# Matmul operands moved to 2 KB boundaries of SBUF in a minLSTM and gated FFN kernel

## The chip, the cores and the metric

The kernel runs on one NeuronCore of a Trainium2 chip. The metric is the device time of one execution in microseconds; lower is better. The kernel before was timed three times, with a median of 727.69 us.

## What is computed

The input x has 8192 tokens of 512 features in float32. It is normalised over the features (xn), and two branches are added to it. The first is a gated recurrence over all 8192 tokens:

```python
z_fast = sigmoid(xn @ W_zf + b_zf);  h_tilde_fast = xn @ W_hf + b_hf      # 512 -> 256
h_fast = parallel_scan(1.0 - z_fast, z_fast * h_tilde_fast)
z_slow = sigmoid(xn @ W_zs + b_zs);  h_tilde_slow = xn @ W_hs + b_hs      # 512 -> 256
h_slow = parallel_scan(1.0 - z_slow, z_slow * h_tilde_slow)
h_combined = concatenate([h_fast, h_slow])
attn = sigmoid(h_combined @ W_g + b_g) * h_combined                       # 512 -> 512
```

The second is a shared feed-forward part, `square(relu(xn @ Ws1)) @ Ws2` (512 to 256 to 512), and routed experts whose share is truncated to 0 unless one router logit beats the second by a wide margin. The result is x + attn + ffn.

## The kernel before

Tokens run along the free dimension, features lie on the partitions. A tile is 512 tokens (TOK), so there are 16 tiles. Each engine has an instruction stream of its own, written out by hand and tied together by semaphores; tile 0 and tile 15 are written out apart, the 14 between them in a loop of two tiles per turn.

Every float32 product is made of three matmuls in the faster float32r format. Each operand is split into a high part (what float32r keeps) and a low part (the rest), and the helper `three` issues, for each block k of 128 input features, high weight times high input, low weight times high input, and high weight times low input (line 786). The weight block, 128x128, is the operand that is loaded into TensorE ("LDWEIGHTS", PEld in the profile), the block of inputs, 128x512, is the moving one, streamed through it. In the names of the profile `pj<-xT_lo,wz_hi` is the product of moving xT_lo with weight wz_hi into a PSUM bank pj. One tile has 18 products of 128 output features: z and h for c = 0 to 3 (8 products with 12 matmuls each, moving xT_hi or xT_lo), 2 of the first FFN layer (w1, 12 each, moving xT), 4 gate products (wg, 12 each, moving h_hi or h_lo) and 4 of the second FFN layer (w2, 6 each, moving hidT_hi or hidT_lo): 192 matmuls per tile, 3072 in all. In tile 0 the first two products, and in tile 15 the last one, are done in two halves of 256 tokens, so that 30 of the 3072 become 60 of 256 columns, and 3042 of 512 columns are left.

Around TensorE, VectorE (DVE) normalises x, turns it (xn_q to xT), makes the low parts, scans, multiplies and adds; ScalarE (ACT) does the sigmoids and the high parts; GpSimd (POOL) does the inverse deviation; the DMA queue of SyncE loads x, moves the normalised tile from x_tok to xn_q in 16 transfers per tile (`move_xn`, line 250) and stores the result.

SBUF is handed out by `sb` calls, one behind another in the order in which they are written. In the built program the first of them, wz_hi, begins at byte 16512 of each partition, which is 128 bytes past a multiple of 2 KB. All weight parts are multiples of 4 KB long, so each begins 128 bytes past a multiple of 2 KB too. A weight block of 128 columns is 512 bytes long in each partition and begins 128, 640, 1152 or 1664 bytes past such a multiple (output block m = 0 to 3 of a 512-wide weight; the last runs over the 2 KB boundary). xT_hi, xT_lo, h_hi, h_lo, hidT_hi and hidT_lo stand behind the input buffers and the small statistics tensors, and each of their rows of 512 tokens (2 KB in each partition) begins 960 bytes past a multiple of 2 KB, so that every full row runs over a boundary.

Of the kernel before, what the change touches and what calls it, by code (L numbers as in the profile page):

```python
# [6 lines left out]
F32R = mybir.dt.float32r  # L7
# [5 lines left out]
P = 128  # L13
TOK = 512
# [4 lines left out]
def minlstm_gated_moe_kernel(  # L19
# [26 lines left out]
    K = D // P  # L46
    KF = F // P
# [18 lines left out]
    with ctx:  # L66
        def sb(name, shape, dt=F32):
            return ctx.enter_context(nc.sbuf_tensor(name, shape, dt))
# [4 lines left out]

        wz_hi, wz_lo = sb("wz_hi", [P, K, D], F32R), sb("wz_lo", [P, K, D], F32R)
        wh_hi, wh_lo = sb("wh_hi", [P, K, D], F32R), sb("wh_lo", [P, K, D], F32R)
        wg_hi, wg_lo = sb("wg_hi", [P, K, D], F32R), sb("wg_lo", [P, K, D], F32R)

        w1_hi, w1_lo = sb("w1_hi", [P, K, F], F32R), sb("w1_lo", [P, K, F], F32R)  # L80
        w2_hi, w2_lo = sb("w2_hi", [P, KF, D], F32R), sb("w2_lo", [P, KF, D], F32R)
        wz_in, w2_in = sb("wz_in", [P, K, D])[:, :, :], sb("w2_in", [P, KF, D])[:, :, :]
        wr_in = sb("wr_in", [P, K, NE])

# [7 lines left out]
        var_eps = sb("var_eps", [P, SB])  # L92
        minus_half = sb("minus_half", [P, SB])
        mean_rstd_all = sb("mean_rstd_all", [P, NB, 2])
        xT_hi, xT_lo = sb("xT_hi", [P, K, TOK], F32R), sb("xT_lo", [P, K, TOK], F32R)
        z = sb("z", [P, 2, TOK])
        a = sb("a", [P, 2, TOK])
        zh = sb("zh", [P, 2, TOK])
        h = sb("h", [P, K, TOK])
        h_hi, h_lo = sb("h_hi", [P, K, TOK], F32R), sb("h_lo", [P, K, TOK], F32R)  # L100
        gate = sb("gate", [P, K, TOK])
        relu = sb("relu", [P, KF, TOK])
        hid = sb("hid", [P, KF, TOK])
        hidT_hi, hidT_lo = sb("hidT_hi", [P, KF, TOK], F32R), sb("hidT_lo", [P, KF, TOK], F32R)
        y = sb("y", [P, G, P])
        yT = sb("yT", [P, 2, G, Q])

# [850 lines left out]
```

## Time and profile before

| | us |
|---|---|
| median of 3 runs (727.66 to 727.71) | 727.69 |
| the profiled execution | 727.45 |
| its span, from the first to the last instruction | 725.7 |
| TensorE busy | 715.2 |
| weight loads busy | 588.4 |
| VectorE busy | 532.1 |
| ScalarE busy | 241.0 |
| GpSimd busy | 24.2 |

The profile is of one execution. Its own time is the span and 1.75 us around it. A matmul is pipelined: the profile gives each some 390 ns from its start to its end, but the next one starts 229 ns after it, and it is this step from start to start that counts. Starts in the timeline are rounded to 10 ns, so a step is read over many matmuls. "PEclk" is the clock that TensorE was granted, as a share of 2.4 GHz.

### The profile page before, as it was taken

The numbers are of one execution on the slowest core, as the hardware profiler recorded it, in microseconds if no ns is written. First come the engines' busy times: TensorE is split into PE (matmuls) and PEld (weight loads), VectorE is DVE, ScalarE is ACT, GpSimd is POOL, SyncE is SP. The second block draws the span as 40 slices with busy tenths as digits, with TensorE's granted clock in tenths as the row PEclk, the third lists the DMA queues.
The fourth block names the chain that finished last, engine by engine and source line by source line (L and its number), as shares of the span: only waits on it lengthen the run. The fifth ranks groups of instructions, "written<-read, shape, count | busy, mean of one in ns | idle before, by whom it ended". The sixth has DMA issues, their size and how long they took to land.

```text
span 725.7 us, 9909 instructions
## 1 busy us (share of the span) xinstructions
PE 715.2 (99%) x3176; PEld 588.4 (81%) x3176; DVE 532.1 (73%) x895; ACT 241.0 (33%) x403; POOL 24.2 (3%) x38
## 2 busy tenths in 40 slices
PE   9999999999999999999999999999999999999995
PEld 8788888888888888888888888888888888888884
DVE  5898676776768668677786767767686786777666
ACT  3543323323233332423333233233333324234230
POOL 4000000000000000000000000000000000000000
PEclk9999999999999999999999999999999999999998
DMA  8825315253341634406253251533416254160502
GB/s 259 181 84 117 116 30 132 72 123 108 64 109 58 137 94 100 117 24 145 77 116 116 39 131 61 126 105 74 103 54 142 89 110 118 21 141 14 117 1 59
DMA packets 115136, 70.49 MB, mean 97 GB/s; under 512 B 7345, under 2 KB 106161, under 8 KB 115121
## 3 DMA queue, kind: packets, MB, share of 16 engines
q1 hardware_dynamic: 112432, 68.20, 38.6%
q10 hardware_dynamic: 2528, 2.10, 0.9%
q8 instruction: 8, 0.13, 0.1%
q14 instruction: 8, 0.06, 0.0%
q0 software_dynamic: 160, 0.01, 0.0%
HBM read 37.77 MB, written 16.78 MB: 75 GB/s over the span
## 4 chain that ended last, share of the span: by engine, by line
PE 95%; DVE 1%; issue 0%; DVEq 0%
PE pj L786 95%; DVE stats L452 0%; DVE h L581 0%; DVE yT L660 0%; PE tp L786 0%; DVE yT L649 0%; DVE wz_lo L513 0%; DVE y L664 0%; DVE mean_rstd L462 0%; PE tp L842 0%; DVE var_eps L464 0%; DVEq L174 0%; DVE y L652 0%; DVEq L663 0%
## 5 line engine op out<-in xcount | busy, mean ns | idle before, releaser
L568 DVE SCALAR_TENSOR_TENSOR zh<-pj,bias,z 128x512 f32<-128x512 f32 x64 | 48.0, 750 | 108.7 <-PE pj L786 96.6
L392 ACT ACTIVATE z<-pj,bias 128x512 f32<-128x512 f32 x64 | 44.0, 688 | 239.4 <-PE pj L786 237.0
L786 PE MATMUL pj<-xT_lo,wz_hi 128*128 128x512 f32 (+1 forms) x260 | 101.5, 390 | 0.0
L786 PE MATMUL pj<-xT_lo,wh_hi 128*128 128x512 f32 (+1 forms) x260 | 101.5, 390 | 0.0
L786 PE MATMUL pj<-xT_hi,wz_lo 128*128 128x512 f32 (+1 forms) x260 | 101.0, 388 | 0.0
L786 PE MATMUL pj<-xT_hi,wh_lo 128*128 128x512 f32 (+1 forms) x260 | 101.0, 388 | 0.0
L786 PE MATMUL pj<-h_lo,wg_hi 128*128 128x512 f32 x256 | 100.8, 394 | 0.0
L786 PE MATMUL pj<-xT_hi,wz_hi 128*128 128x512 f32 (+1 forms) x260 | 100.2, 386 | 0.3 <-DVE wz_lo L513 0.3
L786 PE MATMUL pj<-h_hi,wg_lo 128*128 128x512 f32 x256 | 100.3, 392 | 0.0
L786 PE MATMUL pj<-xT_hi,wh_hi 128*128 128x512 f32 (+1 forms) x260 | 100.1, 385 | 0.0
L786 PE MATMUL pj<-h_hi,wg_hi 128*128 128x512 f32 x256 | 99.5, 389 | 0.0
L426 ACT ACTIVATE gate<-pj,bias 128x512 f32<-128x512 f32 x64 | 44.0, 687 | 130.5 <-PE pj L786 130.5
L581 DVE TENSOR_TENSOR_SCAN h<-a,h,zh 128x512 f32<-128x512 f32 x60 | 76.8, 1280 | 0.5
L608 DVE TENSOR_TENSOR gate<-gate,h 128x512 f32<-128x512 f32 x64 | 43.5, 680 | 35.4 <-ACT gate L426 35.4
L786 PEld LDWEIGHTS pj<-xT_hi,wz_hi 128*128 128x128 f32 x260 | 48.8, 188 | 11.4 <-DVE wz_lo L513 0.7
L786 PEld LDWEIGHTS pj<-xT_hi,wh_lo 128*128 128x128 f32 x260 | 48.8, 188 | 11.1
L786 PEld LDWEIGHTS pj<-xT_hi,wz_lo 128*128 128x128 f32 x260 | 48.8, 188 | 10.9
L786 PEld LDWEIGHTS pj<-xT_hi,wh_hi 128*128 128x128 f32 x260 | 48.8, 188 | 10.6
L786 PEld LDWEIGHTS pj<-h_hi,wg_lo 128*128 128x128 f32 x256 | 48.0, 188 | 11.2
L786 PEld LDWEIGHTS pj<-h_hi,wg_hi 128*128 128x128 f32 x256 | 48.0, 188 | 10.8
L786 PEld LDWEIGHTS pj<-xT_lo,wh_hi 128*128 128x128 f32 x260 | 48.9, 188 | 9.4
L786 PEld LDWEIGHTS pj<-xT_lo,wz_hi 128*128 128x128 f32 x260 | 48.9, 188 | 9.4
(94 smaller groups left out, 1120.0 us busy)
## 6 DMA issues: line engine op xcount, KB each, us to landing
x_q<-in_L_attn_x_dram SPq DMA_DIRECT2D x64, 256.0 KB, 4.9
x_tok<-in_L_attn_x_dram SPq DMA_DIRECT2D x15, 1024.0 KB, 5.3
xn_q<-x_tok SPq DMA_DIRECT2D x240, 64.0 KB, 2.1
out_dram<-y SPq DMA_DIRECT2D x60, 256.0 KB, 4.1
gate<-in_L_attn_W_g_dram SPq DMA_DIRECT2D x4, 256.0 KB, 8.2
x_tok<-in_L_attn_x_dram SPq DMA_DIRECT2D x2, 256.0 KB, 3.9
x_tok<-in_L_attn_x_dram ACTq DMA_DIRECT2D x2, 256.0 KB, 4.2
hid<-in_L_ffn_Ws_dram SPq DMA_DIRECT2D x4, 128.0 KB, 5.8
```

Source lines behind the costliest of these rows:

```text
L392: act.activation(z[:, c % 2, :], u[:, :], ACT.Sigmoid, bias=bias[:, c:c + 1]).then_inc(z_a_ready, 1)
L426: act.activation(gate[:, m, :], pj_bank(GATE[m])[:, :], ACT.Sigmoid, bias=bias[:, 2 * K + m:2 * K + m + 1]).then_inc(gate_ready, 1)
L568: dve.scalar_tensor_tensor(zh[:, c % 2, :], pj_bank(Z_H + 2 * c + 1)[:, :], bias[:, K + c:K + c + 1], z[:, c % 2, :], ALU.add, ALU.mult).t ...
L581: dve.tensor_tensor_scan(h[:, c, :], a[:, c % 2, :], zh[:, c % 2, :], 0.0 if first else h[:, c, TOK - 1:TOK], ALU.mult, ALU.add).then_inc( ...
L608: dve.tensor_tensor(gate[:, m, :], gate[:, m, :], h[:, m, :], ALU.mult).then_inc(gated_ready, 1)
L786: mm = pe.matmul(dst, st, mv, start=(i == 0 and j == 0), stop=end)
```

## The change

One tensor that nothing uses, `row_start` of 1920 bytes in each partition, is put in front of the weights. The six moving operands (xT_hi, xT_lo, h_hi, h_lo, hidT_hi, hidT_lo) are handed out directly behind the weights instead of further down.

```diff
+        row_start = sb("row_start", [P, (2048 - 128) // 4])
         wz_hi, wz_lo = sb("wz_hi", [P, K, D], F32R), sb("wz_lo", [P, K, D], F32R)
...
         w2_hi, w2_lo = sb("w2_hi", [P, KF, D], F32R), sb("w2_lo", [P, KF, D], F32R)
+        xT_hi, xT_lo = sb("xT_hi", [P, K, TOK], F32R), sb("xT_lo", [P, K, TOK], F32R)
+        h_hi, h_lo = sb("h_hi", [P, K, TOK], F32R), sb("h_lo", [P, K, TOK], F32R)
+        hidT_hi, hidT_lo = sb("hidT_hi", [P, KF, TOK], F32R), sb("hidT_lo", [P, KF, TOK], F32R)
         wz_in, w2_in = sb("wz_in", [P, K, D])[:, :, :], sb("w2_in", [P, KF, D])[:, :, :]
...
-        xT_hi, xT_lo = sb("xT_hi", [P, K, TOK], F32R), sb("xT_lo", [P, K, TOK], F32R)
         z = sb("z", [P, 2, TOK])
...
         h = sb("h", [P, K, TOK])
-        h_hi, h_lo = sb("h_hi", [P, K, TOK], F32R), sb("h_lo", [P, K, TOK], F32R)
...
         hid = sb("hid", [P, KF, TOK])
-        hidT_hi, hidT_lo = sb("hidT_hi", [P, KF, TOK], F32R), sb("hidT_lo", [P, KF, TOK], F32R)
```

No instruction is added, removed or put in another place on any engine; only addresses differ. Where the tensors begin in each partition, in bytes:

| tensor | before | past a multiple of 2 KB | after | past a multiple of 2 KB |
|---|---|---|---|---|
| wz_hi (first weight) | 16512 | 128 | 18432 | 0 |
| w1_hi | 65664 | 128 | 67584 | 0 |
| w2_lo (last weight) | 77952 | 128 | 79872 | 0 |
| xT_hi | 127936 | 960 | 83968 | 0 |
| h_hi | 164800 | 960 | 100352 | 0 |
| hidT_hi | 197568 | 960 | 116736 | 0 |
| x_tok | 94464 | 256 | 137344 | 128 |
| xn_q | 110848 | 256 | 153728 | 128 |

## Rows read from the trace of the kernel before

**Rows 1.** The page: its busy line, granted clock and chain.
```profile
PE 715.2 (99%) x3176; PEld 588.4 (81%) x3176; DVE 532.1 (73%) x895; ACT 241.0 (33%) x403; POOL 24.2 (3%) x38
PEclk9999999999999999999999999999999999999998
PE 95%; DVE 1%; issue 0%; DVEq 0%
```
**Rows 2.** The chain that ended last, in order: start us, us, what.
```profile
23.54 0.60 DVE wz_lo L513
24.15 0.04 issue
24.19 676.00 PE pj L786 x2952
700.19 0.22 PE tp L842 x2
700.41 16.02 PE pj L786 x72
716.43 0.72 PE tp L786 x6
...
719.84 0.43 DVE y L664
```
**Rows 3.** Timeline, TensorE, first matmul of successive products: start us, us, line, operands.
```profile
364.93 0.39 PE L786 MATMUL pj<-xT_hi,wz_hi 128*128 128x512 f32 x1
...
381.41 0.39 PE L786 MATMUL pj<-xT_hi,wz_hi 128*128 128x512 f32 x1
...
384.16 0.39 PE L786 MATMUL pj<-xT_hi,wh_hi 128*128 128x512 f32 x1
...
386.91 0.39 PE L786 MATMUL pj<-xT_hi,w_hi 128*128 128x512 f32 x1
...
392.40 0.39 PE L786 MATMUL pj<-h_hi,wg_hi 128*128 128x512 f32 x1
...
397.89 0.39 PE L786 MATMUL pj<-hidT_hi,w_hi 128*128 128x512 f32 x1
...
399.27 0.39 PE L786 MATMUL pj<-h_hi,wg_hi 128*128 128x512 f32 x1
...
408.88 0.39 PE L786 MATMUL pj<-xT_hi,wz_hi 128*128 128x512 f32 x1
```
**Rows 4.** Stretches of 44 us: length, busy and instructions per engine, PEclk, DMA.
```profile
106.00:150.00 44.00, 44.00 (x193) 36.08 (x193) 32.40 (x54) 14.43 (x24) 1.01 (x1) 1.00 0.39 96
...
670.00:714.00 44.00, 44.00 (x194) 35.73 (x194) 29.19 (x46) 12.76 (x21) 0.00 (x0) 1.00 0.22 49
```
**Rows 5.** Timeline, TensorE, the 256-column matmuls in tile 0 and tile 15.
```profile
12.75 0.28 PE L786 MATMUL pj<-xT_hi,wz_lo 128*128 128x256 f32 x1
...
13.93 0.28 PE L786 MATMUL pj<-xT_lo,wz_hi 128*128 128x256 f32 x1
...
14.28 0.28 PE L786 MATMUL pj<-xT_hi,wh_lo 128*128 128x256 f32 x1
...
18.13 0.28 PE L786 MATMUL pj<-xT_lo,wh_hi 128*128 128x256 f32 x1
...
715.68 0.28 PE L786 MATMUL pj<-hidT_hi,w_lo 128*128 128x256 f32 x1
...
716.86 0.28 PE L786 MATMUL tp<-hidT_lo,w_hi 128*128 128x256 f32 x1
```
**Rows 6.** Groups by line and shape: count, busy us, mean ns, idle before.
```profile
L786 PE MATMUL pj<-h_lo,wg_hi 128*128 128x512 f32 x256 | 100.8, 394 | 0.0
L786 PE MATMUL pj<-h_hi,wg_lo 128*128 128x512 f32 x256 | 100.3, 392 | 0.0
L786 PE MATMUL pj<-h_hi,wg_hi 128*128 128x512 f32 x256 | 99.5, 389 | 0.0
...
L786 PEld LDWEIGHTS pj<-h_lo,wg_hi 128*128 128x128 f32 x256 | 48.1, 188 | 9.7
```
**Rows 7.** Timeline of the queue of SyncE: the move to xn_q and the next load.
```profile
380.58 10.36 SPq L250 DMA_DIRECT2D xn_q<-x_tok  x16
392.60 0.39 SPq L255 DMA_DIRECT2D x_tok<-in_L_attn_x_dram  x1
```
**Rows 8.** Timeline of VectorE in the same tile.
```profile
393.84 0.70 DVE L481 STREAM_TRANSPOSE xT<-xn_q 128x512 f32<-128x512 f32 x1
...
407.86 0.68 DVE L486 TENSOR_TENSOR xT_lo<-xT,xT_hi 128x512 fp32r<-128x512 f32 x1
```
**Rows 9.** Transfers from x_tok to xn_q: from issue to landing.
```profile
DMA to landing us min/median/max: 2.0/2.1/3.2
```

## The prediction, before the changed kernel was run

> **What bounds the kernel now.** I read the page's busy line first: TensorE is busy for 99% of the span, at full granted clock (2.4 GHz), and the chain that ended last is TensorE for 95% [rows 1]. The chain in order of time says what a change would have to touch. From 24.19 us on, 2952 matmuls of line 786 follow one another for 676.00 us, without a wait that the chain would show; 0.22 us go to a small sum, then 72 and 6 more matmuls take 16.02 and 0.72 us, and from 717.15 us on some 8.5 us are the last turning, adding and storing [rows 2]. With the first 24.19 us that is 24.19 + 676.00 + 0.22 + 16.02 + 0.72 + 8.5 = 725.65, the span of 725.7 us; 1.75 us around it make the profiled execution's own 727.45 us, and the median of the runs is 0.24 us above that. So the time is a number of matmuls times a step: 676.00 / 2952 = 229.0 ns. Anything that leaves this step alone can move only the first 24 and the last 9 us.
>
> **What the step depends on.** At 2.4 GHz, one column per cycle, 512 columns are 213.3 ns, so 15.7 ns of each step are something else. The question is whether addresses are in it. The trace of before has a good deal of variety in addresses, and I looked for a step that follows it.
>
> Weights. The block of output features m = 0 lies inside a 2 KB stretch, that of m = 3 runs over its end. The z product of m = 0 starts at 364.93 and that of m = 3 at 381.41, six products later: 16.48 / 72 = 228.9 ns for the lot. The z product of m = 3 alone, 381.41 to 384.16, is 2.75 us or 229.2 ns per matmul, and the h product of m = 3, 384.16 to 386.91, the same [rows 3]. A run over the boundary costs a weight load nothing that shows in the step.
>
> Moving operands. xT, h and hidT lie at three very different places, and the products with xT (384.16 to 386.91, 12 matmuls), with h (392.40 to 397.89, two products, 5.49 / 24 = 228.8 ns) and with hidT (397.89 to 399.27, 6 matmuls, 230 ns with the rounding) have one step [rows 3]. But all three have the same 960 bytes past a multiple of 2 KB, so full rows can't tell whether running over a boundary costs something. The halves can: a half row of 256 tokens is 1 KB, the first half lies from byte 960 to 1984 of its stretch, inside, and the second runs over the end. In tile 15, six matmuls take the first half and six the second, and from 715.68 to 716.86 they are 10 steps in 1.18 us, 118 ns, first and second half alike. In tile 0 the first twelve go from 12.75 to 13.93, again 118 ns, with a first half; the next 35, with first halves and second halves, go from 14.28 to 18.13, 34 steps in 3.85 us, 113.2 ns [rows 5]. There are two paces for one shape, but they do not go with the boundary: a first half is seen at either pace, and so is a second half.
>
> Company. If the extra 15.7 ns were other engines or transfers at the same SBUF, they would grow with them. From 106 to 150 us VectorE is busy for 32.40 us and the DMA share is 0.39, from 670 to 714 us it is 29.19 us and 0.22, and there are 193 and 194 matmuls in 44 us [rows 4]. The step is the same.
>
> **The change part by part.** It removes and adds no instruction on any engine, and moves none: the only terms are the step, and the transfers and vector operations whose operands have new addresses.
>
> The step: 3042 matmuls of 512 columns. Every address pattern that the trace has leaves it at 229.0 ns, so I take a change of 0. The bounds are the nearest rows. Below: the fast pace of the 256-column matmuls, 113.2 ns, is 106.7 ns of columns and 6.5 ns besides; the same 6.5 ns beside 213.3 make 219.8, 9.2 ns less than 229.0, or 3042 x 9.2 = 28.0 us. Above: the mirror of it, 28.0 us more. Between them are three kinds of matmul that the profile keeps apart, whose durations are 389, 392 and 394 ns [rows 6]: were all like the shortest, (3 + 5) / 3 = 2.7 ns and 8.1 us would go; were all like the longest, (5 + 2) / 3 = 2.3 ns and 7.1 us would be added.
>
> What the chip's notes say of it: the Trainium skill, "TensorE: Matmul & The Clock Gate", section "Wait — 56ns, not 53.3ns?", gives 215.7 ns as the start-to-start step of warm back-to-back matmuls of 512 columns. The trace differs, with 229.0 ns. If the 13.3 ns between them were the misaligned operands and nothing else, that page's figure would make the sum 40.5 us smaller, some 687.2 us by an estimate from it.
>
> Weight loads: 188 ns each against a step of 229, with 9.7 us idle before 256 of them, 38 ns each [rows 6]. They are hidden under the running matmul, and would show only if one grew by more than some 40 ns. I take 0.
>
> Transfers: x_tok and xn_q go from 256 to 128 bytes past a multiple of 2 KB. The 16 moves of a tile leave from 380.58 on and have landed when the queue's next load goes out, at 392.60 [rows 7]; VectorE first needs them at 393.84 [rows 8], 1.24 us later. Its last low part for the next tile ends at 408.54, and the matmul that needs it (k = 3, nine steps behind the 408.88 of [rows 3]) starts at 410.94, which is another 2.4 us. So a move may be later by 1.2 us with no effect on VectorE and by some 3.6 us with none on TensorE; one takes 2.1 us from issue to landing, 3.2 at most [rows 9]. I take 0. If the cover were gone, each us more would come 15 times, 15 us in all.
> A rule speaks against the change here: the Trainium skill, "DMA: Bandwidth & Descriptors", section "How a descriptor splits into AXI transactions", says that a piece which doesn't start on a multiple of 256 bytes costs an extra partial transfer; x_tok and xn_q did start on one, and now don't. By that rule a 512-byte piece would take about a quarter longer by an estimate, half a microsecond on 2.1: the slack above holds it, and the sum stays the same. No row of before shows such a piece.
>
> The first 24.19 us: the same operations, with DMAs into other addresses. At most the wait at its end, some 0.5 us in which TensorE stood for wz_lo [rows 2], can vanish, and a landing can be 1.1 us later (3.2 against 2.1) [rows 9]. So -0.6 to +1.1 us, and I take 0.
>
> The sum: 727.45 + 0, and with the 0.24 us to the median **727.7 us**, by itself from 727.1 to 728.8.
>
> **The rivals.** A, no change: as above. For it is that nothing in the trace follows an address or a neighbour; against it, that no full row has been seen that starts on a 2 KB boundary, and that 15.7 ns per step have no owner.
> B, the fast pace: matmuls of one shape are seen at 113.2 and at 118 ns, so there is something by which TensorE streams slower than it can, and the full rows are all on the slow side. If aligned rows bring all to the fast one, 28.0 us go: 699.7 us, with the rounding 698.5 to 702. Against it, the same addresses were seen at both paces, which makes it a matter of how a run of matmuls was entered.
> B', more of the excess goes than the fast pace lacks, at most all 15.7 ns: 3042 x 15.7 = 47.8 us, 679.9 us. It has B's evidence against it, and also that not even the fast pace of the rows reaches so low. The skill's page named above would put it at 687.2 us by an estimate.
> C, partly better: the three kinds of matmul all become like the shortest, 719.6 us.
> D, partly worse: they all become like the longest, 734.8 us.
> E, slower by neighbourhood: weights and moving operands are now side by side (w2_lo ends where xT_hi begins), and TensorE reads both at once. If loads and moving rows get into each other's way, the step grows; it decides from a load that is some 40 ns longer than the 188 of now. At the mirror price of 28.0 us it gives 755.7 us. Against it: wz_hi and xT_hi are 109 KB apart and w1_hi and xT_hi 61 KB, and the products of both have the same 2.75 us for 12 matmuls or 5.49 for 24 (386.91 to 392.40) [rows 3]; how near they lie has not mattered over that distance, though nothing is as near now as after.
> F, the moves to xn_q come later than the 3.6 us of slack: VectorE's turning of tile t + 1 becomes what ends last, and TensorE waits at each tile. At 1 us each, 15 times, 742.7 us. It decides from landings above 5.7 us, and the longest now is 3.2.
> That the change doesn't do what it says is excluded: the addresses of the built program begin on multiples of 2 KB.
>
> **How the numbers follow.** About 0.2%, some 1.5 us, is what a measurement of this kernel can tell from no change. A 0.70; B 0.12; B' 0.02; C 0.05; D 0.05; E 0.04; F 0.02. Faster are B, B' and C, 0.19; the same is A, 0.70; slower are D, E and F, 0.11. The likeliest is A, and its time is the forecast. Its own range has 0.70, too little for 8 in 10; the next case by weight is B, and with C, which lies between, the range from 698.5 to 728.8 holds 0.87. B' below it and D to F above, 0.13 together, are left out.
>
> **What would show it.** If A is right, the profile after has the long piece of the chain at 676 us within half a microsecond, 229.0 ns per matmul, product starts 2.75 us apart, and the durations 389, 392 and 394 ns as before. B shows as a step of about 220 ns and a long piece of about 649 us; then some wait that is hidden now may come up behind it, since VectorE has 32.40 of 44 us of work per tile [rows 4]. C and D show in the durations. E shows in loads longer than 188 ns, or in a step that differs between w1 (nearer to xT) and wz (further from it). F shows as idle time of TensorE before the first z product of each tile, and as a longer landing of xn_q. What would make the prediction wrong is a cost that hangs on something that does not vary in the trace. The moving rows of before all begin 960 or 1984 bytes past a multiple of 2 KB, both 64 past a multiple of 128, and the weight blocks all begin 128 past a multiple of 512; if the step depends on where a row begins within a stretch of 128 or 512 bytes, nothing here could have told it.

## The result: 0.9% faster, and where the time went

The changed kernel took a median of 721.3 us (721.21 to 721.36, 4 runs) against 727.69 us (4 runs of the kernel before beside them): a ratio of 0.9912, with a 95% interval from 0.9895 to 0.9929. The profiled execution took 721.33 us, its span is 719.5 us, against 727.45 and 725.7 before.

The page of the kernel after, the same three lines as [rows 1]:

```profile
PE 708.8 (99%) x3176; PEld 588.3 (82%) x3176; DVE 532.2 (74%) x895; ACT 241.0 (33%) x403; POOL 24.2 (3%) x38
PEclk9999999999999999999999999999999999999998
PE 95%; DVE 1%; issue 0%; DVEq 0%
```

TensorE's busy time went from 715.2 to 708.8 us, all other engines stayed where they were to 0.1 us. The chain that ended last, in order of time (start us, us, what), for [rows 2]:

```profile
23.85 0.60 DVE wz_lo L514
24.45 0.04 issue
24.49 669.52 PE pj L787 x2952
694.02 0.22 PE tp L843 x2
694.23 15.90 PE pj L787 x72
710.13 0.73 PE tp L787 x6
...
713.54 0.42 DVE y L665
```

The long piece has the same 2952 matmuls and is 6.48 us shorter: 669.52 / 2952 = 226.8 ns from start to start instead of 229.0. The 72 behind it give another 0.12 us. Against that the long piece starts 0.30 us later, at 24.49 us. Together that is 6.3 us, against the 6.2 us by which the span is shorter. The chain has the same pieces as before. The groups by line and shape show that it is the matmuls themselves (count, busy us, mean ns, idle before):

```profile
L787 PE MATMUL pj<-h_hi,wg_hi 128*128 128x512 f32 x256 | 99.7, 389 | 0.0
L787 PE MATMUL pj<-h_hi,wg_lo 128*128 128x512 f32 x256 | 99.6, 389 | 0.0
L787 PE MATMUL pj<-h_lo,wg_hi 128*128 128x512 f32 x256 | 99.6, 389 | 0.0
...
L787 PEld LDWEIGHTS pj<-h_lo,wg_hi 128*128 128x128 f32 x256 | 48.1, 188 | 10.0
```

In [rows 6] the three kinds had 389, 392 and 394 ns, now all have 389; the weight loads have their 188 ns as before. In the 14 tiles of the loop the steps were 225.8, 229.2 and 231.7 ns in turn, 228.9 on average, and are an even 226.7 ns now. A matmul's duration in the profile is its step and some 162 ns of pipeline, so in these two kernels the durations can be read as steps: 388 is 225.8, 389 is 226.7, 392 is 229, 394 is 231.7.

The 256-column matmuls went the other way. Timeline of TensorE after, the two ends of the first stretch in tile 0, to compare with [rows 5]:

```profile
13.02 0.28 PE L787 MATMUL pj<-xT_lo,wz_hi 128*128 128x256 f32 x1
...
18.42 0.28 PE L787 MATMUL pj<-xT_lo,wh_hi 128*128 128x256 f32 x1
```

These are 45 steps in 5.40 us, 120.0 ns each, where there had been 113.2 and 118. The 256-column matmuls of tile 0 begin 0.15 us later than before (12.70 against 12.55) and the last of them 0.29 us later (18.42 against 18.13), so that their steps make up about half of the 0.30 us by which the long piece starts later. VectorE's first multiplication (`zh`) waits for the last of them, and starts 0.30 us later too (18.83 against 18.53). Where the first 0.15 us come from is open.

### The profile page after: what moved, and what is told of

Same layout as the page of the kernel before. It is cut to its first block, busy times and chain, and to the rows that moved or that the text cites. A ratio compares the mean times of both kernels' runs of the same rounds, so it can differ in the third digit from the quotient of the medians.

```text
span 719.5 us, 9909 instructions
## 1 busy us (share of the span) xinstructions
PE 708.8 (99%) x3176; PEld 588.3 (82%) x3176; DVE 532.2 (74%) x895; ACT 241.0 (33%) x403; POOL 24.2 (3%) x38
## 4 chain that ended last, share of the span: by engine, by line
PE 95%; DVE 1%; issue 0%; DVEq 0%
PE pj L787 95%; DVE stats L453 0%; DVE h L582 0%; DVE yT L661 0%; PE tp L787 0%; DVE yT L650 0%; DVE wz_lo L514 0%; DVE y L665 0%; DVE mean_rstd L463 0%; PE tp L843 0%; DVE var_eps L465 0%; DVEq L175 0%; DVE y L653 0%; DVEq L664 0%
## 5 line engine op out<-in xcount | busy, mean ns | idle before, releaser
L787 PEld LDWEIGHTS pj<-h_lo,wg_hi 128*128 128x128 f32 x256 | 48.1, 188 | 10.0
```

Source lines behind the costliest of these rows:

```text
L787: mm = pe.matmul(dst, st, mv, start=(i == 0 and j == 0), stop=end)
```

## The experiments

In all of them the instructions and the order are the same; only addresses differ. The word distance below means: from where a weight block begins to where a moving row begins, in bytes. Since rows and blocks lie at multiples of 512 bytes within their tensors, all pairs of a kernel have one distance within 512 bytes, unless a kernel below gives its tensors different ones. Before, it is 960 - 128 = 832, and after 0.

### Undoing the change by halves: alignment, neighbourhood or distance

Theory A: a row that begins on a 2 KB boundary is cheaper. Theory R: only the distance counts. Theory N: the moving operands stand in a better part of SBUF behind the weights.

e1_order: the new order without the unused tensor (the diff is against the changed kernel; those that follow are against the kernel before unless they say otherwise).

```diff
-        row_start = sb("row_start", [P, (2048 - 128) // 4])
```

> The moving operands directly behind the weights as in the change, but without the unused tensor in front: weights and moving rows both begin 128 bytes past a multiple of 2 KB, so nothing is aligned, but the distance from a weight's start to a moving row's start is a multiple of 2 KB. Theory A (a full moving row that begins on a 2 KB boundary does not run over one, and that saves time): step as before, 228.9 ns, about 727.7 us. Theory R (TensorE reads weights and moving rows at once, and what counts is the distance between where the two begin, within 2 KB): step 226.7 ns, about 721.3 us. Theory N (the neighbourhood: the moving operands stand in another part of SBUF): 721.3 us too.

Measured: 721.23 us, 0.991 of the kernel before (0.9893 to 0.9926). All of the gain, with nothing aligned: weights and rows begin 128 bytes past a multiple of 2 KB. Theory A falls.

e2_pad: the unused tensor in front, the order of before.

```diff
+        row_start = sb("row_start", [P, (2048 - 128) // 4])
         wz_hi, wz_lo = sb("wz_hi", [P, K, D], F32R), sb("wz_lo", [P, K, D], F32R)
```

> Only the unused tensor of 1920 bytes in front, everything else in the order of before: weights begin on multiples of 2 KB, moving rows 832 bytes past one (960 - 128), and the distance between them within 2 KB is 832 bytes as before. Theory A for the moving rows: 727.7 us, step 228.9 ns. A for the weights (their alignment matters): about 721.3 us. Theory R: exactly as before, 727.7 us and the same three kinds of matmul with 389, 392 and 394 ns. Theory N: 727.7 us.

Measured: 727.70 us, 0.9998 (0.9989 to 1.0008). No gain. The groups of e2_pad say more than the total:

```profile
L787 PE MATMUL pj<-h_hi,wg_lo 128*128 128x512 f32 x256 | 100.8, 394 | 0.0
L787 PE MATMUL pj<-h_hi,wg_hi 128*128 128x512 f32 x256 | 100.4, 392 | 0.0
L787 PE MATMUL pj<-h_lo,wg_hi 128*128 128x512 f32 x256 | 99.4, 388 | 0.0
```

The same three durations as in [rows 6], but on other kinds: 394 has moved from the low input to the low weight. So the pattern of three never belonged to high and low parts; it is a rhythm that repeats every three matmuls. Which of them gets which place can change at fixed addresses: in the kernel before, in the last tile, behind the small sum at 700.19, the gate products have steps of 231.7, 225.8 and 229.2 ns in the order in which all tiles of the loop had 225.8, 229.2 and 231.7.

e3_mov_only: the new order, and 1920 unused bytes between w2_lo and xT_hi, so that the rows are aligned and the weights are not (against e1_order).

```diff
+        gap = sb("gap", [P, 1920 // 4])
         xT_hi, xT_lo = sb("xT_hi", [P, K, TOK], F32R), sb("xT_lo", [P, K, TOK], F32R)
```

> The moving operands behind the weights with an unused 1920 bytes between the two: weights 128 bytes past a multiple of 2 KB as before, moving rows on multiples of 2 KB, distance 1920 bytes within 2 KB. Theory A (moving rows alone decide): 721.3 us, step 226.7 ns. Theory R: neither of the two steps need come out, since the distance is a third one; a step between 220 and 232 ns, 700 to 737 us. Theory N: 721.3 us.

Measured: 738.26 us, 1.0143 (1.0126 to 1.016): slower than before, outside the 737 us that I had allowed for theory R. Its chain has

```profile
24.58 686.24 PE pj L787 x2952
```

which is 232.5 ns per matmul. The steps repeat every seven matmuls (232, 241, 232, 231, 232, 228 and 230 ns), and the weight load that starts with the one of 241 ns takes 192 ns; the others keep 187 or 188. Rows that begin on 2 KB boundaries, directly behind the weights, are the worst of these four: A and N both fall here.

e4_far: the order of before, with 1216 unused bytes ahead of xT_hi.

```diff
+        gap = sb("gap", [P, 1216 // 4])
         xT_hi, xT_lo = sb("xT_hi", [P, K, TOK], F32R), sb("xT_lo", [P, K, TOK], F32R)
```

> The order of before with an unused 1216 bytes ahead of xT_hi: weights and moving rows both begin 128 bytes past a multiple of 2 KB, and the moving operands stay where they were, 47 KB and more behind the weights. Theory R: 721.3 us, step 226.7 ns. Theory A and theory N: 727.7 us, step 228.9 ns.

Measured: 721.09 us, 0.9908 (0.9892 to 0.9925). Chain:

```profile
24.31 669.49 PE pj L787 x2952
```

All of the gain with the moving operands within 1216 bytes of where they always were and nothing aligned. Distance 0 accounts for the whole gain of the change.

### How far the distance counts

The next eight kernels give the products with xT, those with h and (in four) those with hidT a distance of their own, so that one run reads two or three. Each is one timed execution. They have the new order without the unused tensor in front, as e1_order.

```diff
+        gap_x = sb("gap_x", [P, r1 // 4])
         xT_hi, xT_lo = sb("xT_hi", [P, K, TOK], F32R), sb("xT_lo", [P, K, TOK], F32R)
+        gap_h = sb("gap_h", [P, (r2 - r1) // 4])
         h_hi, h_lo = sb("h_hi", [P, K, TOK], F32R), sb("h_lo", [P, K, TOK], F32R)
```

> The order of the change without the pad in front, and unused bytes ahead of xT_hi and of h_hi, so that the distance from a weight's start to a moving row's start is 32 bytes for the products with xT and 96 for those with h and hidT (within 2 KB; before 832, after 0). Each group shows a step of its own. Theory R-fine (the distance counts down to a few SBUF lines): both steps differ from 226.67 and 228.89 ns. Theory R-coarse (the distance counts only in pieces of 64 bytes or more): the products with xT have 226.67 ns. Total between 700 and 745 us.

> Distance 64 bytes for xT, 192 for h and hidT. The kernel before has a distance of 832, which is 320 within 512 and 64 within 256. If the distance counts within 256 bytes, the products with xT have the step of before, 228.89 ns; if it counts within 512 or more, they have another. Total between 700 and 745 us.

> Distance 256 bytes for xT, 320 for h and hidT. If it counts within 512 bytes, the products with h have the step of before (832 is 320 within 512), 228.89 ns. If within 256, those with xT have the step of after, 226.67 ns, and those with h 228.89. If within 1 KB or 2 KB, neither is known. Total between 700 and 745 us.

> Distance 128 bytes for xT, 448 for h and hidT. The kernel with only the moving rows aligned had 1920, which is 128 within 256 and 384 within 512, at a mean step of 232.4 ns. If the distance counts within 256 bytes, the products with xT have 232.4 ns here too. Total between 700 and 745 us.

Measured: 741.51, 732.77, 724.17 and 739.32 us. s3_256_320 decides the range over which the distance counts; its groups:

```profile
L788 PE MATMUL pj<-h_hi,wg_hi 128*128 128x512 f32 x256 | 100.9, 394 | 0.0
L788 PE MATMUL pj<-h_lo,wg_hi 128*128 128x512 f32 x256 | 100.4, 392 | 0.0
L788 PE MATMUL pj<-h_hi,wg_lo 128*128 128x512 f32 x256 | 99.5, 389 | 0.0
L788 PE MATMUL pj<-xT_hi,wz_hi 128*128 128x512 f32 x252 | 98.7, 392 | 0.3 <-DVE wz_lo L515 0.3
...
L788 PE MATMUL pj<-xT_hi,wh_hi 128*128 128x512 f32 x252 | 98.0, 389 | 0.0
L788 PE MATMUL pj<-xT_hi,wh_lo 128*128 128x512 f32 x252 | 98.0, 389 | 0.0
L788 PE MATMUL pj<-xT_lo,wh_hi 128*128 128x512 f32 x252 | 98.0, 389 | 0.0
```

At 256 the products of xT with wh have the even 389 ns of distance 0. Those with wz are up to 392 only because the first twelve matmuls of a tile stand behind products with hidT at the other distance: from 57.21 to 59.98 us they have 230.8 ns each, and from then on 226.7. At 320 the products with h have the three durations of before, whose 832 is 64 within 256. s2_64_192 has the step of before for xT at 64 as well (228.9 ns), and s4_128_448 has for xT at 128 the 232.4 ns and the very pattern of seven steps of e3_mov_only, whose 1920 is 128 within 256. The distance counts within 256 bytes, not within 512 or 2048. That it is the distance and not the place of the rows alone was tested at distances 0 and 64 (weights at 0 and at 128 past a multiple of 256); at all other distances the weights are at 128.

For places between these, the two parts of an operand were cut from one longer tensor at a chosen byte:

```diff
-        xT_hi, xT_lo = sb("xT_hi", [P, K, TOK], F32R), sb("xT_lo", [P, K, TOK], F32R)
+        def pair_at(name, blocks, skip):
+            n = blocks * TOK
+            both = sb(name, [P, 2 * n + 64], F32R)[:, skip // 4:skip // 4 + 2 * n]
+            return [both[:, i * n:(i + 1) * n].rearrange("p (k t) -> p k t", k=blocks) for i in range(2)]
+        xT_hi, xT_lo = pair_at("xT_parts", K, 16)
```

> Order of the change, the hi and lo part of each moving operand cut from one tensor at a chosen place. Distance from a weight's start to a moving row's start, within 256 bytes: xT 16, h 48, hidT 80. So far, within 256 bytes: 0 gives a step of 226.67 ns, 32 and 96 give 233.33, 64 gives 228.89, 128 gives 232.4, 192 gives 233.33. Theory L (it counts in SBUF lines of 16 bytes): the odd lines have steps of their own, which nothing so far tells, between 220 and 235 ns. Theory B (it counts in pieces of 32 bytes or more): xT has 226.67, h 233.33, hidT 228.89 ns.

> The same with distances of xT 112, h 144 and hidT 160 bytes within 256. Theory L: steps of their own, between 220 and 235 ns. Theory B: xT 233.33 as at 96, h 232.4 as at 128, hidT unknown. If 0 is the best place there is, no group comes below 226.67 ns, and the total lies between 721 and 742 us.

> The same with distances of xT 176, h 208 and hidT 240 bytes within 256. Theory L: steps of their own. Theory B: h 233.33 as at 192. If 0 is the best place there is, no group comes below 226.67 ns; if TensorE's fixed 6.7 ns per matmul (the fast pace of 256 columns, 113.3 ns) can be had for 512 columns too, one of these places shows 220 ns.

> Moving rows begin 4 bytes (xT) and 8 bytes (h) past distance 0, hidT at 0. Theory L (SBUF lines of 16 bytes are what counts, and the start within a line doesn't): both at 226.67 ns, 721.2 us. If a row that begins inside a line touches one line more and that costs: a step above 226.67, up to 231.67 as at 16 bytes, so up to 736 us.

Measured: 737.03, 736.89, 737.23 and 746.25 us. The mean step by distance, worked out from the starts of the matmuls in the 14 tiles of the loop, without those just behind a change of distance:

| distance within 256 bytes | step, ns | read in |
|---|---|---|
| 0 | 226.7 | the kernel after, e1, e4, s3 |
| 4 | 236.6 | q1 (xT) |
| 8 | 233.3 | q1 (h) |
| 16 | 231.7 | m1 (xT) |
| 32 | 233.3 | s1 (xT) |
| 48 | 233.2 | m1 (h) |
| 64 | 228.9 | the kernel before, e2, s2, s3 |
| 80 | 231.1 | m1 (hidT) |
| 96 | 233.3 | s1 (h) |
| 112 | 231.1 | m2 (xT) |
| 128 | 232.4 | e3, s4 (xT) |
| 144 | 233.1 | m2 (h) |
| 160 | about 234 | m2 (hidT) |
| 176 | 231.1 | m3 (xT) |
| 192 | 233.3 | s2 (h), s4 (h) |
| 208 | 234.5 | m3 (h) |

The products with hidT are 6 or 12 matmuls long, and a run needs some six to twelve matmuls to find its rhythm, so their values are rough; at 240 they were between 226 and 234 ns, depending on what ran before, and no step can be given. Of the places read, 0 is the best and no mean comes near the 220 ns of the fast pace. Theory B, that it counts in pieces of 32 bytes, falls (16 is not like 0), and so does theory L's second half: a row that begins 4 bytes past distance 0 costs the most of all, and the total of 746.25 us lies outside the 736 allowed. An even step is no sign of the best place either: at 192 the products with h have an even 233.3 ns in s4_128_448, and 231 and 236 in turn, with the same mean, in s2_64_192. The chain of q1_4_8_0:

```profile
24.52 694.11 PE pj L791 x2952
```

### Which two reads meet

A distance can work in two ways: between a matmul and its own weight, or between a matmul and the next weight, which is loaded while the row streams. With one distance for everything the two can't be told apart. In the traces the load of the next weight starts some 3 ns after a matmul starts and takes 188 ns, so it lies within that matmul's step. p1_lo_shift moved only the low weights on, by 64 bytes (against e1_order, as the two below; one timed execution each).

```diff
-        wz_hi, wz_lo = sb("wz_hi", [P, K, D], F32R), sb("wz_lo", [P, K, D], F32R)
+        wz_hi, gap_wz, wz_lo, rest_wz = sb("wz_hi", [P, K, D], F32R), sb("gap_wz", [P, 16]), sb("wz_lo", [P, K, D], F32R), sb("rest_wz", [P, 48])
```

and the same for wh, wg, w1 and w2.

> The order of the change with everything at distance 0 within 256 bytes, and then only the five low weight parts moved on by 64 bytes: distance 0 for the high weights, 192 (minus 64) for the low ones. Of three matmuls in a row (high weight with high input, low weight with high input, high weight with low input) one has the low weight. Theory N (a matmul is slowed by the load of the next weight, which reads SBUF while its own row streams): the step behind the first of the three grows, since the low weight is loaded during it; in a stable pattern steps near 233, 227, 227 ns. Theory O (a matmul is slowed by where its own weight lay): the step behind the second of the three grows: 227, 233, 227. Neither: all three grow alike, or another pattern. Total between 721 and 735 us by N and O.

Measured: 734.29 us. Groups:

```profile
L786 PE MATMUL pj<-h_hi,wg_lo 128*128 128x512 f32 x256 | 101.7, 397 | 0.0
L786 PE MATMUL pj<-h_hi,wg_hi 128*128 128x512 f32 x256 | 100.5, 392 | 0.0
...
L786 PE MATMUL pj<-h_lo,wg_hi 128*128 128x512 f32 x256 | 99.6, 389 | 0.0
```

The steps are 229.2, 235.8 and 228.3 ns in the order of the three: neither 233, 227, 227 nor 227, 233, 227. All grew, the one with the low weight most. This favours the own weight a little and settles nothing.

p2_rows_128 makes each row k of wz, wh, wg, w1, xT and h 128 bytes longer than its data. Every matmul's own pair is then at distance 0, and only the load of the next k's weight is at 128. p3_rows_128_own_128 is the same with xT and h 128 bytes further on.

```diff
+        def spaced(name, rows, n):
+            return sb(name, [P, rows, n + 32], F32R)[:, :, 0:n]
-        wz_hi, wz_lo = sb("wz_hi", [P, K, D], F32R), sb("wz_lo", [P, K, D], F32R)
+        wz_hi, wz_lo = spaced("wz_hi", K, D), spaced("wz_lo", K, D)
```

> Every row k of wz, wh, wg, w1 and of xT and h is 128 bytes longer than its data, so rows k = 0 to 3 begin 0, 128, 0, 128 past the same place within 256 bytes. A matmul's own weight and moving row are at distance 0 always; but during the last of the three matmuls of a k, the weight of the next k is loaded, at a distance of 128. The products of w2 with hidT are left at distance 0. Own-pair theory: all steps 226.67 ns, 721.2 us. Next-load theory: the products with xT and h have a step above 226.67 ns on average (one load in three at 128, which alone gives 232.4 ns; between 227.5 and 232 ns), 724 to 736 us, and w2 with hidT stays at 226.67.

> The converse: rows as in p2_rows_128, and all xT and h 128 bytes further on. A matmul's own weight and row are at distance 128 always; during the last of the three of a k the weight of the next k is loaded at distance 0, during the other two the next weight is at 128. Own-pair theory: as with everything at 128, the products with xT and h at a mean of 232.4 ns and the same pattern of seven steps (241, 232, 231, 232, 228, 230, 232). Next-load theory: another pattern, of period three, and a mean that differs from 232.4 ns.

Measured: p2_rows_128 took 730.19 us, between the two. Groups:

```profile
L789 PE MATMUL pj<-h_lo,wg_hi 128*128 128x512 f32 x256 | 101.4, 396 | 0.0
L789 PE MATMUL pj<-h_hi,wg_hi 128*128 128x512 f32 x256 | 100.6, 393 | 0.0
...
L789 PE MATMUL pj<-h_hi,wg_lo 128*128 128x512 f32 x256 | 99.7, 390 | 0.0
...
L789 PEld LDWEIGHTS pj<-xT_hi,wh_lo 128*128 128x128 f32 x260 | 49.9, 192 | 11.1
```

The third matmul, during which the next k's weight is loaded at 128, has 396 ns and a step of 232.5, the first of the next k, right behind it, has 230.9, and the second has 226.7 again. The products of w2 with hidT, which were left alone, have 226.7 but for the first matmul behind a gate product, which has the 230.9 too. With every own pair at 0 the own-pair theory had foreseen 226.7 throughout, so it falls as the only cause. The load of the next weight explains this if its effect is felt for one matmul more, as it is here, where the load that runs during that one takes 192 ns. It then explains p1 too, though there the larger growth is in the matmul after. Two confounds stay. Lengthened rows also put 128 bytes between one moving row and the next, and in p1 and p2 successive weights are no longer at distance 0 from each other (64 and 128 bytes). Neither can be all of it, since in the kernels with one distance both are at 0 and the step still differs. So of the two theories the next load is the one that can be held for all kernels as a single cause; that is an argument and not a proof, and no kernel here takes it apart from the confounds.

p3_rows_128_own_128 took 735.33 us with steps of 231.7, 232.5 and 232.5 ns. The pattern has a period of three, as the next-load theory says, and not the seven steps of the own-pair theory. But the mean of 232.2 is hardly different from the 232.4 of everything at 128, where the next-load theory had foreseen another and the own-pair theory this one. Each is half right, so it adds little.

## Why the prediction was wrong, point by point

**What bounds the kernel** was right: a number of matmuls times a step. All of the gain is in that step, and the parts beside it moved by 0.3 us, inside the -0.6 to +1.1 allowed for the opening. About half of that came from the 256-column matmuls, for which the prediction had no term.

**What the step depends on** is the step that failed. The prediction went through every variety of address that the trace of before has (blocks m = 0 to 3, the places of xT, h and hidT, first and second halves) and found one step for all. The reading was right and the conclusion, a change of 0 in the step, was not: it measured 2.2 ns less, 228.9 to 226.7, or 6.7 us over 3042 matmuls. Those addresses differ by multiples of 256 bytes from each other, so the quantity that decides, the distance within 256 bytes, was 64 in every single matmul. The list of what would make the forecast wrong says almost this (the rows are all 64 past a multiple of 128, the weights 128 past one of 512), but it names no price, and all cases in which the kernel becomes faster have 0.19 together, against 0.70 for no change. The range of 698.5 to 728.8 us does hold the 721.3, but by luck: it reaches so low only for rival B, which did not happen, and the forecast's own 727.1 to 728.8 does not hold it. "Nothing in the trace varies it" was taken for "it has no effect".

**The three durations of 389, 392 and 394 ns** were taken for a property of the three kinds of matmul. e2_pad, and the last tile of the kernel before, show that they are a rhythm. They were a sign in the trace that something periodic lengthens the steps.

**The two paces of the 256-column matmuls** were rightly put down to something other than the 2 KB boundary, and wrongly used to size rival B. Its 219.8 ns was never seen; no distance gave less than 226.7.

**The rivals.** What happened comes nearest to rival C, that all kinds become like the shortest, which had no mechanism and 0.05, so that its nearness is partly luck. Its 719.6 us is 1.7 us from the measured 721.3: the durations of [rows 6] gave 2.7 ns, and the step fell by 2.2, because 389 is a mean that takes in the last tile, with a matmul of 502 ns behind the small sum and 15 of 394 ns (the others have 388, a step of 225.8), and all went to 389, not to 388. The rest of the difference, 0.3 us, is the later opening. Rival E had the right pair of operands, the weights and the moving rows, and the wrong kind of nearness: not how many kilobytes they are apart, but where they begin within 256 bytes. It also looked for longer loads, and in this change the loads kept their 188 ns. At other distances some grow by 4 ns, for instance one in seven in e3_mov_only and one in three in p2_rows_128. e3_mov_only shows that another choice of addresses would have cost 1.4%.

**The step of the page in B'** was not reached. The Trainium skill, "TensorE: Matmul & The Clock Gate", section "Wait — 56ns, not 53.3ns?", gives 215.7 ns; the 226.7 ns of these runs are still 11 ns above, and nothing here tells what those are.

**The transfers** were rightly costed at 0. The queue of SyncE and VectorE in the kernel after, for [rows 7] and [rows 8]:

```profile
377.55 10.36 SPq L251 DMA_DIRECT2D xn_q<-x_tok  x16
389.56 0.39 SPq L256 DMA_DIRECT2D x_tok<-in_L_attn_x_dram  x1
```

```profile
390.65 0.70 DVE L482 STREAM_TRANSPOSE xT<-xn_q 128x512 f32<-128x512 f32 x1
```

The moves take the same 10.36 us to issue, and 1.09 us are left between the next load and VectorE's first turning, where there had been 1.24. From issue to landing it is

```profile
DMA to landing us min/median/max: 2.0/2.1/2.9
```

as in [rows 9]. The quarter more that the prediction estimated from the Trainium skill ("DMA: Bandwidth & Descriptors", section "How a descriptor splits into AXI transactions") for pieces off a multiple of 256 bytes doesn't show in the landing of these.

## What to carry to other kernels

Where TensorE is the bound and its matmuls stream 4-byte rows of 512 columns with a new 128x128 weight for each, look at the step from start to start, not at the busy share, and at whether it repeats in a pattern of several matmuls: here the patterns went with distances other than 0. Try the weight blocks and the moving rows at the same place within 256 bytes; a few unused bytes do it, and the worst kernel here takes 3.5% more than the best (746.25 against 721.1 us). For 256 columns this is not the best place, as told below, and other shapes and formats weren't run. And before saying that a trace shows no effect of a quantity, write down its values in that trace: if they are all the same, it shows nothing.

## What the hardware showed that was not expected

A matmul of 128x512 float32r with a load of 128x128 for each had mean steps between 226.7 and 236.6 ns by nothing but the distance between the two operands within 256 bytes. In each kernel the means of the 14 tiles of the loop differ by 0.6 ns at most, with VectorE, ScalarE and the transfers at work beside them. The Trainium skill, "TensorE: Matmul & The Clock Gate", section "Step-by-step: what each phase is for", describes two independent read ports of TensorE into SBUF, one for the moving operand and one for the weights. These runs differ from that in so far as a matmul's time depends on where its rows and the weights lie to each other, up to 10 ns of a step; that the two reads hold each other up is the likely reason, but was only argued. What lies behind the 256 bytes is open too, and the table has no simple law: 64 is better than 128, and 4 bytes are worse than 16.

For 256 columns the order of places is another one: 120.0 ns at distance 0, 113.3 or 117.8 at 64, and 113.3 in tile 15 of s4_128_448, where hidT was at 192 within 256. At 64 the pace doesn't belong to the place in the kernel: the kernel before has 118 and then 113.3 ns in tile 0 and 118 in tile 15, and e2_pad 117.8 in tile 0 and 113.3 in tile 15. A kernel of narrower matmuls may have its best place elsewhere; which one, and why 64 has two paces, stays open.
